# Seven projections of each image issued ahead of their slot's value products, the first queries stacked by GpSimd, projections summed by channel half, another prologue

### What is the reference?

```python
# layer 0, x of shape (16, 256, 32, 32)
xt = x.reshape(B, C, H * W).transpose(0, 2, 1)
qkv = (xt @ Wp.T + bp).reshape(B, -1, 4, 3 * 64)
q, k, v = jnp.split(qkv, 3, axis=-1)
attn = softmax(einsum('bihd,bjhd->bijh', q, k) * 64 ** -0.5, axis=2)
res = einsum('bijh,bjhd->bihd', attn, v).reshape(B, -1, 256) @ Wo.T + bo + xt
# layer 1
h = group_norm(x, norm_w, norm_b)
q, k, v = jnp.split(einsum('oc,bchw->bohw', qkv_w, h), 3, axis=1)
attn = softmax(einsum('bnc,bcm->bnm', q, k) * 256 ** -0.5, axis=-1)
out = x + einsum('oc,bchw->bohw', proj_w, einsum('bnm,bmc->bnc', attn, v)) + proj_b
```

### What does the change do?

Seven fillers of an image (slots 7, 9, 11, 17, 25, 27 and 30: Va, Vb, K1, Q1, g1, va, vb) are issued ahead of the value products and transposes of their slot, on TensorE, ScalarE and VectorE alike. Q0 is written whole by ScalarE and VectorE (one pass each, the lower words to o_f), and GpSimd makes the three copies that stack heads 0 and 1; the scores of head 0 wait for these copies. Projections loop over the channel halves outside and the token halves inside, and wait for each half of their input when they come to it. In the prologue K0 and Q0 go ahead of w2, the lead-in has one slot less, the loads of the three later weights are issued ahead of the small vectors, the first half of x has its lower words from VectorE, the tasks y0 and y1 stand in slots 21 and 27, and the load for y1 is issued ahead of one row of reciprocals.

```diff
-EARLY = ()
+EARLY = (7, 9, 11, 17, 25, 27, 30)
...
-PRO_FILL = {0: "w0", 1: "w1", 2: "w2", 3: "K0", 4: "Q0", 5: "w3", 6: "w4", 7: "w5", 8: "Va", 9: "Vb", 14: "Q1", 16: "K1"}
-PRO_DO = {0: ["x0", "x1"], 13: ["VS"], 20: ["y0"], 24: ["y1"], 33: ["O0"]}
+PRO_FILL = {0: "w0", 1: "w1", 2: "K0", 3: "Q0", 4: "w2", 5: "w3", 6: "w4", 7: "w5", 9: "Va", 10: "Vb", 13: "Q1", 15: "K1"}
+PRO_DO = {1: ["x0", "x1"], 3: ["q0"], 12: ["VS"], 21: ["y0"], 27: ["y1"], 32: ["O0"]}
...
-    lead_in = 9 + LEAD
+    lead_in = 8 + LEAD
...
-    slots[10].stat = ("bo", 0)
-    for s in (20, 24):
+    slots[11].stat = ("bo", 0)
+    for s in (21, 27):
         slots[s].do = [(slots[s].do[0][0], 1)]
     for n, start in enumerate(starts):
-        put(start, NEXT_FILL, {15: ["VS"]}, n + 1)
+        put(start, NEXT_FILL, {1: ["q0"], 15: ["VS"]}, n + 1)
...
+            sp.dma_start(raw_wo, Wo.rearrange("(a p) c -> p a c", p=P)).then_inc(w_loaded, 16)
+            sp.dma_start(raw_pj, proj_w.rearrange("(a p) c -> p a c", p=P)).then_inc(w_loaded, 16)
+            sp.dma_start(raw_l1[:, 0:6, :], qkv_w.rearrange("(a p) c -> p a c", p=P)).then_inc(w_loaded, 16)
...
-            sp.dma_start(raw_wo, Wo.rearrange("(a p) c -> p a c", p=P)).then_inc(w_loaded, 16)
-            sp.dma_start(raw_pj, proj_w.rearrange("(a p) c -> p a c", p=P)).then_inc(w_loaded, 16)
-            sp.dma_start(raw_l1[:, 0:6, :], qkv_w.rearrange("(a p) c -> p a c", p=P)).then_inc(w_loaded, 16)
...
             spread_row(("H", 0, 1, 0))
-            spread_row(("H", 1, 0, 0), reuse=("ring_full", (("H", 1, 1, 0), IT - 1)))
             sp.wait_ge(split_lo, at("split_lo", ("y0", 1)))
             load_x(1, 1)
+            spread_row(("H", 1, 0, 0), reuse=("ring_full", (("H", 1, 1, 0), IT - 1)))
...
                         pe.wait_ge(k_dup[h // 2], (n + 1) * K_COPIES * 16)
                         if h == 0:
-                            pe.wait_ge(lo_done, at("lo_done", ("Q0", n)))
+                            pe.wait_ge(q0_moved, at("q0_moved", ("q0", n, 2)))
                         else:
                             pe.wait_ge(q_moved, (n + 1) * Q_COPIES * 16)
...
-            def by_channel(dst, w_hi, w_lo, a_h, a_l):
-
-                for j in range(2):
-                    cols = slice(j * HALF, (j + 1) * HALF)
-                    last = products(dst[:, cols], [
-                        (l[cc], r[:, cc, cols]) for cc in range(CC)
-                        for l, r in ((w_hi, a_h), (w_hi, a_l), (w_lo, a_h))])
+            def by_channel(dst, w_hi, w_lo, a_h, a_l, ready=None):
+
+                for cc in range(CC):
+                    for j in range(2):
+                        cols = slice(j * HALF, (j + 1) * HALF)
+                        if ready:
+                            ready(cc, j)
+                        last = products(dst[:, cols], [
+                            (l[cc], r[:, cc, cols]) for l, r in ((w_hi, a_h), (w_hi, a_l), (w_lo, a_h))],
+                            start=cc == 0, stop=cc == CC - 1)
                 return last
...
-                    if name == "K0":
-                        if n == 0:
-                            pe.wait_ge(lo_done, at("lo_done", ("w1", 0)))
-                        x1 = ("x1" if n == 0 else "y1", n)
-                        pe.wait_ge(split_hi, at("split_hi", x1))
-                        pe.wait_ge(split_lo, at("split_lo", x1))
+                    if name == "K0" and n == 0:
+                        pe.wait_ge(lo_done, at("lo_done", ("w1", 0)))
+
+                    def channels(cc, j):
+                        if name == "K0" and j == 0:
...
+                            else:
...
                 elif name[0] == "W":
-                    pe.wait_ge(split_hi, at("split_hi", ("O0", n)))
-                    pe.wait_ge(pool_hi, at("pool_hi", ("O1b", n)))
-                    pe.wait_ge(split_lo, at("split_lo", ("O1b", n)))
+                    def attention(cc, j):
+                        if (cc, j) == (0, 0):
+                            pe.wait_ge(split_hi, at("split_hi", ("O0", n)))
+                            pe.wait_ge(split_lo, at("split_lo", ("O0", n)))
+                        elif cc == 1:
+                            part = ("O1" + "ab"[j], n)
+                            pe.wait_ge(pool_hi, at("pool_hi", part))
+                            pe.wait_ge(split_lo, at("split_lo", part))
...
-                    pe.wait_ge(pool_hi, at("pool_hi", ("h1", n)))
-                    pe.wait_ge(split_lo, at("split_lo", ("h1", n)))
+                    def normed(cc, j):
+                        if j == 0:
+                            pe.wait_ge(pool_hi, at("pool_hi", (f"h{cc}", n)))
+                            pe.wait_ge(split_lo, at("split_lo", (f"h{cc}", n)))
...
-                        else:
-                            act.wait_ge(o_scaled, at("o_scaled", ("H", 2, 0, n - 1) if n > 1 else ("H", 1, 0, 0)))
-                    if name == "Q0":
-                        upper(q_st[low, 0, :], src[low, :], bias=bias0[low, 0, 0:1]).then_inc(even_done, 1)
-                        last = upper(q_st[low, 1, :], src[high, :], bias=bias0[high, 0, 0:1])
-                    else:
-                        last = upper(dst[:, 2 * pair, :], src[:, :], bias=bias0[:, t, pair:pair + 1])
+                    last = upper(dst[:, 2 * pair, :], src[:, :], bias=bias0[:, t, pair:pair + 1])
...
-                if (h, c) == (0, 0) and n:
-
-                    act.wait_ge(split_lo, at("split_lo", ("O0", n - 1)))
+                if (h, c) == (0, 0):
+
+                    act.wait_ge(q0_moved, at("q0_moved", ("q0", n, 2)))
...
                 elif name == "Q0":
-                    lower(q_st[high, 0, :], src[low, :], q_st[low, 0, :], bias=bias0[low, 0, 0:1])
-                    dve.wait_ge(hi_done, at("hi_done", key))
-                    last = lower(q_st[high, 1, :], src[high, :], q_st[low, 1, :], bias=bias0[high, 0, 0:1])
+                    if n:
+                        dve.wait_ge(split_lo, at("split_lo", ("O0", n - 1)))
+                    last = lower(o_f[:, 0, :], src[:, :], q_st[:, 0, :], bias=bias0[:, 0, 0:1])
...
-                if name == "VS":
+                if name == "x0":
+                    dve.wait_ge(split_hi, at("split_hi", key))
+                    lower(chan_lo[:, 0, :], stage_of(name), chan_hi[:, 0, :]).then_inc(x0_lo, 1)
...
+                    if name == "q0":
+
+                        moves = [(q_st[low, 1, :], q_st[high, 0, :].bitcast(F32), hi_done),
+                                 (q_st[high, 1, :], o_f[high, 0, :], lo_done), (q_st[high, 0, :], o_f[low, 0, :], lo_done)]
+                        for i, (dst, moved, made) in enumerate(moves):
+                            if behind:
+                                pool.wait_ge(*behind)
+                            pool.wait_ge(made, at("hi_done" if i == 0 else "lo_done", ("Q0", n)))
+                            pool.tensor_copy(dst, moved).then_inc(q0_moved, 1)
+                            behind, halves = (q0_moved, at("q0_moved", ("q0", n, i))), True
```

More of the change, by code:

```diff
@@ L213 @@
     "hi_done": [f for f in fills_in_order() if f[0] not in NO_HI],
-    "even_done": [f for f in fills_in_order() if f[0] == "Q0"],
+    "q0_moved": [(*key, i) for key in tasks("q0") for i in range(3)],
+    "x0_lo": tasks("x0"),
     "lo_done": fills_in_order(),
@@ L217 @@
     "pool_hi": tasks("O1a", "O1b", "h0", "h1"),
-    "split_lo": tasks("x0", "x1", "y0", "y1", "O0", "O1a", "O1b", "h0", "h1"),
+    "split_lo": tasks("x1", "y0", "y1", "O0", "O1a", "O1b", "h0", "h1"),
     "v3_lo": tasks("VS"),
@@ L321, in build_program @@
         row_back, row_sent = (S["row_back0"], S["row_back1"]), sem("row_sent")
-        even_done = S["even_done"]
+        q0_moved, x0_lo = S["q0_moved"], S["x0_lo"]
         hi_done, lo_done, acc_lower, acc_done = S["hi_done"], S["lo_done"], S["acc_lower"], S["acc_done"]
@@ L607, in filler @@
                     t, pair = "QK".index(name[0]), int(name[1])
-                    if name == "K0":
-                        if n == 0:
-                            pe.wait_ge(lo_done, at("lo_done", ("w1", 0)))
-                        x1 = ("x1" if n == 0 else "y1", n)
-                        pe.wait_ge(split_hi, at("split_hi", x1))
-                        pe.wait_ge(split_lo, at("split_lo", x1))
+                    if name == "K0" and n == 0:
+                        pe.wait_ge(lo_done, at("lo_done", ("w1", 0)))
+                    def channels(cc, j):
+                        if name == "K0" and j == 0:
+                            x = (f"{'y' if n else 'x'}{cc}", n)
+                            pe.wait_ge(split_hi, at("split_hi", x))
+                            if x == ("x0", 0):
+                                pe.wait_ge(x0_lo, 1)
+                            else:
+                                pe.wait_ge(split_lo, at("split_lo", x))
                     cols = slice(pair * P, (pair + 1) * P)
```

(35 more changed lines are left out.)

### What does the profiler show before the change?

One profiled execution on the slowest core, in us unless ns is written; L12 is line 12 of the kernel. 1 busy time (PEld: TensorE's weight loads), 2 busy tenths in 40 slices (PEclk: granted clock), 3 DMA queues, 4 the chain that ended last, 5 costly groups with the idle time before them and its releaser, 6 DMA issues.

```text
span 2808.3 us, 40723 instructions
## 1 busy us (share of the span) xinstructions
PE 2714.8 (97%) x15476; PEld 2265.0 (81%) x15476; DVE 1966.8 (70%) x2729; ACT 1792.4 (64%) x3099; POOL 751.8 (27%) x537
## 2 busy tenths in 40 slices
PE   6799999999999999999999999999999999999999
PEld 5588888788888888888888887888888888888877
DVE  3677776867768677676776767677686776767854
ACT  4676665756657576675666757666575765757743
POOL 0114223141322313223132231412323132231242
PEclk9899999999999999999999999999999999999999
DMA  3231221302222031220312203122120221303100
GB/s 77 49 68 27 66 50 35 72 16 65 51 48 59 26 69 35 53 62 20 76 27 65 52 25 78 18 67 51 46 59 22 63 47 47 67 20 76 22 27 23
DMA packets 121843, 135.04 MB, mean 48 GB/s; under 512 B 79664, under 2 KB 81712, under 8 KB 121648
## 3 DMA queue, kind: packets, MB, share of 16 engines
q1 hardware_dynamic: 121648, 132.44, 21.6%
HBM read 52.44 MB, written 17.04 MB: 25 GB/s over the span
## 4 chain that ended last, share of the span: by engine, by line
PE 81%; DVE 10%; ACT 3%; POOL 2%; DMA 2%; issue 1%; SPq 1%; POOLq 0%; DVEq 0%; ACTq 0%
PE ring L513 45%; PE acc L513 13%; PE tbank L681 12%; PE acc L712 6%; PE acc L714 6%; DVE pt_lo L896 4%; DVE negmax L1002 2%; DVE q_st L899 1%; ACT q_st L747 1%; ACT pt_hi L747 1%; DVE o_f L989 1%; DVE k_ll L899 1%; POOL o_f L1144 1%; DVE x_stage L899 1%; POOL og_lo L1132 1%
## 5 line engine op out<-in xcount | busy, mean ns | idle before, releaser
L747 ACT ACTIVATE pt_hi<-tbank 128x512 fp32r<-128x512 f32 x1280 | 702.6, 596 | 580.3 <-PE tbank L681 570.4
L896 DVE TENSOR_TENSOR pt_lo<-tbank,pt_hi 128x512 fp32r<-128x512 f32 x1280 | 820.8, 682 | 283.2 <-ACT pt_hi L747 282.3
L1002 DVE TENSOR_REDUCE negmax<-ring 128x1 f32<-128x1024 f32 x640 | 775.9, 1212 | 106.9 <-PE ring L513 105.6
L756 ACT ACTIVATE probs<-ring,negmax 128x1024 f32<-128x1024 f32 x640 | 716.2, 1119 | 104.5 <-DVE negmax L1002 101.4
L681 PEld LDWEIGHTS tbank<-ident_word,probs_word 128*128 128x128 f32 x5120 | 507.9, 140 | 143.0 <-DVE pt_lo L896 61.6
L681 PE MATMUL tbank<-ident_word,probs_word 128*128 128x128 f32 x5120 | 537.7, 245 | 29.1 <-DVE pt_lo L896 24.0
L513 PE MATMUL ring<-k_hh,q_st 128*128 128x512 f32 x1024 | 432.0, 422 | 26.9 <-DVE q_st L899 20.7
L513 PE MATMUL ring<-k_ll,q_st 128*128 128x512 f32 x1024 | 403.4, 394 | 0.0
L712 PE MATMUL acc<-pt_hi,v_st 128*128 128x512 f32 x1024 | 402.1, 393 | 0.0
L714 PE MATMUL acc<-pt_lo,v_st 128*128 128x512 f32 x1024 | 402.1, 393 | 0.0
L1083 POOL TENSOR_TENSOR probs<-probs,rden 128x1024 f32<-128x1024 f32 x128 | 242.4, 1894 | 445.0 <-DVE rden L1016 444.9
(11 more groups left out here) (166 smaller groups left out, 3755.3 us busy)
## 6 DMA issues: line engine op xcount, KB each, us to landing
k_hh<-k_hh SPq DMA_DIRECT2D x96, 256.0 KB, 3.6
k_ll<-k_ll SPq DMA_DIRECT2D x96, 256.0 KB, 4.6
x_stage<-in_x_dram SPq DMA_DIRECT2D x31, 512.0 KB, 4.2
resid<-in_x_dram SPq DMA_DIRECT2D x30, 512.0 KB, 6.1
out_dram<-resid SPq DMA_DIRECT2D x60, 256.0 KB, 4.0
q_st<-x_stage SPq DMA_DIRECT2D x32, 256.0 KB, 3.6
rden_row<-rden_rows SPq DMA_DIRECT2D x64, 128.0 KB, 3.8
rden_rows<-rden SPq DMA_DIRECT2D x256, 1.0 KB
```

The source lines that it names most:

```text
L747: return nc.scalar.activation(dst, src, ACT.Identity, **kw)
L756: nc.scalar.activation(probs[:, b, :], ring[ring_buffer(tile)][:, :], ACT.Exp, bias=negmax[:, b:b + 1], accum_out=den[:, b:b + 1]).then_in ...
L896: return nc.vector.tensor_tensor(dst, src, hi.bitcast(F32), ALU.subtract)
L1002: nc.vector.tensor_reduce(negmax[:, b:b + 1], ring[ring_buffer(tile)][:, :], axis=AX.X, op=ALU.max, negate=True).then_inc(max_done, 1)
```

### How long did it take before?

| what | value |
| --- | --- |
| time, median of 3 (lowest to highest) | 2810.55 us (2809.1 to 2813.2) |
| the profiled execution's own time, its span | 2809.99 us, 2808.3 us |
| TensorE (PE) busy | 2714.8 us, 97% |
| VectorE (DVE) busy | 1966.8 us, 70% |
| ScalarE (ACT) busy | 1792.4 us, 64% |
| GpSimd (POOL) busy | 751.8 us, 27% |
| granted TensorE clock, mean | 0.995 |
| TensorE's wait for the load of qkv_w, once, at the start | 9.9 us |

### What happened to the run time?

The edit cost 5.7% of the run time.

The changed kernel took 2970.68 us (2968.43 to 2971.64, 4 runs) against 2810.44 us: a ratio of 1.0567, with a 95% interval of 1.055 to 1.0584. It is 160 us slower, where 30 us faster was forecast.

The account below looks back on a forecast made before the run. TensorE, busy 97% of the span, was taken as the bound, so only waits and gaps could be won. 19 + 8 + 15 + 15 - 33 = 24 us, called 30 us as part may be regained: 2780 us, range 2755 to 2803.

Parts of the forecast that it names:

- Early fillers as a gain: Va, Vb, K1, va and vb: readers get a slot more time, closing gaps too short to be listed, 15 us gained.
- the 0.2 us that was counted as a gain: Estimated gain for each of the five early fillers other than g1 and Q1, in gaps too short to be listed.
- slow case: Waits at g1 and Q1 in full, pt_lo delayed as much again, hidden gaps growing: near 2825 us; slower had chance 0.07.
- g1 and Q1 behind another filler: Each needs the previous slot's filler's ring entry: waits of 1.6 and 0.6 us, over 15 images up to 33 us.
- Q0, W0 and the prologue: Waits removed: Q0's lower words 19 us, W0's last lower words 8 us, prologue 15 us in all.
- the two waits named: Prologue: w2's wait for qkv_w, 9.9 us, and transpose waits before 170 us, 20.2 of 24.0 us.

### Why was the prediction wrong?

The main cause of the slower time is the early place of the seven fillers, the projections put at the head of their slots: TensorE then asks for a buffer of the ring before the exponential has left it, and its waits for the exponential rise to 124.9 us, from 2.0 us with no filler early. With no filler early and all the rest of the change in place, the kernel took 2759.9 us; with them early it took 2970.7 us. In the kernel before, the early places alone added 204 us (one execution).

*Early fillers as a gain (the step that failed).* The prediction gave Va, Vb, K1, va and vb 15 us of gain, for their readers have a slot more time before the next score asks for the ring. It asked what must have left the entry only for g1 and Q1, where the slot before has a filler too; for these five it looked only at what reads the entry afterwards. The ring has two entries. A filler at the head of a slot takes the one of the score two before, which is free only after its row maximum and its exponential. In the kernel before, value products and transposes stand in between and cover that. This could be read from the trace of before, where ScalarE shows the exponential that frees K1's entry:

```profile
692.17 1.12 ACT L756 ACTIVATE probs<-ring,negmax 128x1024 f32<-128x1024 f32 x1 [0.27 <-DVE negmax L1002]
693.18 0.19 ACT L756 ACTIVATION_READ_ACCUMULATOR probs<-ring,negmax 128x1 f32 x1
```

and TensorE, at the same time, goes from the slot's first value product to K1:

```profile
692.11 0.40 PE L712 MATMUL acc<-pt_hi,v_st 128*128 128x512 f32 x1
...
693.75 0.46 PE L513 MATMUL ring<-chan_hi,wp_hi 128*128 128x512 f32 x1
```

K1 at the head of its slot would have been asked for at 692.11 us and allowed at 693.4: 1.3 us of wait, against the 0.2 us that was counted as a gain. With only Va, K1 and va early K1 waited 1.19 us, as a gap of the profile; with all seven, where Vb ahead of it is early too, 1.67 us. At va and vb themselves no wait shows: the score just ahead of them is one of the second layer, twelve products long instead of four, and the exponential is done in that time. No run shows the 0.2 us of gain for any of the five.

*The score behind the transposes.* The moved filler also leaves the slot's transposes and score without anything in between. In slots 7, 11 and 27, each the fourth slot of a unit, the exponential before that score may only start when those transposes have read the old probabilities, which it overwrites; so TensorE waits about 1.35 us more each time. After slots 7 and 11 the next transposes wait another 0.8 to 0.9 us for the lower words of the transposed probabilities (pt_lo), as ScalarE and VectorE now write the filler's words first. With the seven early on TensorE alone that wait is gone (41.1 us in all down to 11.1), while the one for the exponential doubles to 265.4 us. With the fillers of these three slots alone early (Va, K1, va) the loss is 141 us; with Va, Vb and K1 moved one slot on, out of such slots, the kernel with all seven early took 2868.7 us, 102 us less. The prediction had no term for the wait for the exponential. Its slow case added only a delay of pt_lo and ended near 2825 us, 146 us short of what came; its own terms, 33 us of waits and as much again against 42 us of gains, come to some 2835 us.

*g1 and Q1 behind another filler.* Forecast as waits of 1.6 and 0.6 us per image, 33 us in all. These two alone early cost 34 us, with idle stretches of 1.47 and 0.48 us per image: this step was right.

*Q0, W0 and the prologue.* Forecast as gains of 19, 8 and 15 us. Without early fillers the period of an image fell by 2.2 us (171.09 to 168.93), or 32 us over 15 images, where 27 was forecast; the loop over images began 15.9 us earlier (121.59 us against 137.49). Together 51 us were measured against 42 forecast. The copies by GpSimd left no wait of TensorE behind. That the prologue came so near to its 15 us is in part luck. Without early fillers one of the two waits named, 9.9 us for qkv_w, is gone and the other, of the transposes in the first 170 us, falls from 20.2 to 9.9 us. But four new waits of 10.0 us together come (for lower words of x, the copies of K0, o_f and v_st), which the prediction did not have.

The mistake in the sum is thus one of sign and of size in one term: five fillers that were to give 15 us took about 211 - 34 = 177 us, with what the early fillers do to each other counted in.

### What carries over to other kernels?

Work that is moved earlier on the busiest engine leaves a hole where it stood: ask what it covered there (here the way from transposes to exponential to the next score) and which buffer it asks for sooner. In a ring of two, read from the trace when the entry was really free, and hold it against the time at which the moved work would ask. A change of several parts should be taken apart in the timing: here 51 us of gain were hidden behind 211 us of loss.

### What did the runs show of the hardware?

In one run the waits of TensorE cost more than their own length. With the seven fillers early on TensorE alone, ScalarE and VectorE in the order of the kernel before, the kernel took 3165.5 us in one execution, 195 us more than the changed kernel, and the mean granted clock was 0.960 against 0.996. An idle stretch of TensorE in that run:

```profile
958.41 0.50 PE L515 MATMUL ring<-k_hh,q_st 128*128 128x512 f32 x1 [1.94 <-ACT probs L776]
```

Windows around it (window, length, busy us of PE, PEld, DVE, ACT and POOL with instructions, granted clock, DMA share, GB/s):

```profile
957.00:959.40 2.40, 0.99 (x4) 0.86 (x5) 1.10 (x3) 2.36 (x4) 0.00 (x0) 0.96 0.00 0
959.60:962.60 3.00, 3.00 (x14) 2.48 (x13) 2.21 (x2) 0.54 (x2) 0.00 (x0) 0.50 0.00 0
963.50:967.00 3.50, 3.50 (x23) 2.88 (x21) 2.78 (x4) 3.15 (x6) 0.00 (x0) 1.00 0.51 130
```

After the idle stretch of 1.94 us that ended at 958.41 us the granted clock is 0.50, the 1.2 GHz level, and then 1.00, 2.4 GHz, again. The Trainium skill (TensorE: Matmul & The Clock Gate, Part 1: The HAM clock gate) says that TensorE's clock is gated to half or full rate by how busy the engine has been of late; these rows agree. Some 128x512 products are followed by another of them 0.38 to 0.49 us later instead of 0.23: in that run there are 430, which lost 86 us by it; in the kernel after there are 38, which lost 8 us. The waits that the profile lists for TensorE add up to 326 us, against 215 us. So of the 195 us between these two runs, about 80 us are clock and some 110 us are longer waits.
